# Gated delta-rule attention layer: inputs in three loads, another order in the gate setup, another PSUM bank for one projection

## The chip, the cores and the metric

The kernel runs on one core of a Trainium2 chip. Its time is the device time in microseconds (us) of one execution. Three executions of the kernel before gave 2420.01, 2421.88 and 2425.53 us, a median of 2421.88 us. The execution that the profiler recorded took 2422.48 us, of which the span from the first to the last instruction is 2420.5 us.

## The reference

Input: `x` of 2 sequences, 1024 tokens, 256 channels, all in 32-bit floats. First a gated delta-rule attention with 16 key heads and 32 value heads of 128 channels:

```python
mixed_qkv = silu(causal_depthwise_conv(x @ Wqkv.T, conv_w, 4 taps))
query, key_, value = split(mixed_qkv)          # 16, 16 and 32 heads of 128
beta = sigmoid(x @ Wb.T)                       # the write gate, one per token and value head
g = -exp(A_log) * softplus(x @ Wa.T + dt_bias) # the log decay, one per token and value head
# per token:
state = state * exp(g_t)
delta = (v_t - einsum(state, k_t)) * b_t
state = state + outer(k_t, delta)
out = einsum(state, q_t)
# then: RMS norm, times norm_w, times silu(x @ Wz.T), projected by Wout
x = layernorm(x + attention)
x = layernorm(x + x @ (weight * scale).T + bias)
```

## The kernel before

The recurrence is computed in chunks of 128 tokens. An item is one key head and one chunk, for both sequences and both value heads of the key head: four units. There are 16 x 8 = 128 items. Each engine runs its own stream of instructions, tied to the others by semaphores alone.

**Setup.** SyncE (SP) issues all loads on one queue. `xw` holds the transposed input: 8 chunks plus 3 repeated ones, 2882 KB; `wabs` holds Wb and Wa, 64 KB; `cst` holds constants (identity, triangles). Semaphore `in_x` counts the load of `xw`, `in_c` the five loads of constants, `wabs`, dt_bias, A_log and norm_w. TensorE (PE) waits for both and then multiplies every chunk by `wabs` (line 305: 32 instructions, 64 matmul records in the trace, into banks 0 and 1). VectorE (DVE) and ScalarE (ACT) make from the result the write gate (`eb`: copy of the raw values, exp, plus 1, reciprocal) and the log decay (`tt`, `ta`, `ea`, `la`: add dt_bias, absolute value, exp, ln, max with 0, add, times -exp(A_log)); semaphores `pre_d`, `pre_a` and `pre_p` count their steps. All these buffers are pieces of the tile `mp`, by which name the trace shows them. Then PE sums the decays along the tokens (lines 312 to 319: triangular and all-ones matrices), ACT takes five exponentials of the sums (line 553), and SP sends one copy of the sums to DRAM and back as broadcast rows (`gr`).

**Slots.** The work then runs in slots, each of which has a front part for item t+3 (projections q, k, v, z by line 338 and 424, convolution on DVE by line 754, l2 norm, the matrices `mp`), the solving of a triangular system for item t+2, a middle part for item t+1 (`quarters`, line 357), and a back part for item t. The first three slots (t = -3, -2, -1) fill this pipeline and have no back part; 128 turns of a loop body follow. The diagonal blocks of the triangular system are solved by GpSimd (POOL, lines 942 to 963): `mp` goes to DRAM (`m_rows`, line 249), comes back as 32 lanes of 16x16 blocks (line 261), GpSimd runs a chain of small subtractions, and the result goes over DRAM (`from_lanes`, line 256) into `tu` (line 269), for which PE waits ahead of `quarters`.

**PSUM.** There are 8 banks. In a slot the k projection uses bank 2, the q projection bank 4, the two v projections banks 1 and 2, z bank 4, the transposes of k and q bank 1, the products of k with k and q bank 4 (line 468), and the transposes of v bank 3. `project(g, n, done)` (line 335) computes projection n into bank g mod 8. The products in bank 4 are read by DVE in line 829 (`mp`, semaphore `d_mp`, four instructions), so the next q projection waits for `d_mp`. Line 820 (`kd`, semaphore `d_kd`) reads the transposes in bank 1. The first tap of each convolution is an ACT instruction that reads the projection's bank (`tap0`, line 567), the other three are DVE instructions.

Of the kernel before, what the change touches and what calls it, by code (L numbers as in the profile page):

```python
# [8 lines left out]
ACT = mybir.ActivationFunctionType  # L9
# [15 lines left out]
NX = NC + AHEAD  # L25
RING = 4
# [18 lines left out]
def build(nc, xwin, xtok, wall, wab, dtb, alog, normw, wout, fw, fscale, fbias, const, out):  # L45
    ctx = ExitStack()
    with ctx:
# [3 lines left out]
        def sem(name):  # L51
            return ctx.enter_context(nc.semaphore(name))
# [81 lines left out]
        in_x, in_w, in_c, in_wo = sem("in_x"), sem("in_w"), sem("in_c"), sem("in_wo")  # L134
        in_acc, lanes_in, lanes_via, blocks_out, blocks_via, outs, rows_via, rows_in, zeroed = (
# [61 lines left out]
        def _(sp):  # L197
            sp.dma_start(xw[:], xwin).then_inc(in_x, 16)
            sp.dma_start(cst[:], const).then_inc(in_c, 16)

            sp.dma_start(wabs[:], wab).then_inc(in_c, 16)
            sp.dma_start(rows[:, 0:NVH], dtb.broadcast_to([P, NVH])).then_inc(in_c, 16)
            sp.dma_start(rows[:, NVH:2 * NVH], alog.broadcast_to([P, NVH])).then_inc(in_c, 16)
            sp.dma_start(nw[:], normw).then_inc(in_c, 16)
# [11 lines left out]
            sp.wait_ge(pre_d, 17)  # L216
# [81 lines left out]
        def _(pe):  # L298

            pe.wait_ge(in_x, 16)  # L300
            pe.wait_ge(in_c, 16 * 5)
            for cb in range(NC * NB):
                c, b = divmod(cb, NB)
                for k in range(KT):
                    last = nc.tensor.matmul(  # L305
                        ps[cb // 8][:, (cb % 8) * 64:(cb % 8 + 1) * 64], xw[:, c, k, b, TAPS - 1:WIN],
                        wabs[:, k, :], start=k == 0, stop=k == KT - 1)
            last.then_inc(pre_p, 1)

            pe.wait_ge(pre_d, 13)  # L310
# [10 lines left out]
            def body(t, r, cx, loop):  # L321
# [43 lines left out]
                if steady and r == 1:  # L365

                    pe.wait_ge(in_w, loop[0] * 16 + loop[1] * 16 + 16)
                elif not steady and t == -AHEAD:
                    pe.wait_ge(in_w, 16)
                    pe.wait_ge(pre_a, 9)  # L370
                    pe.wait_ge(pre_d, 17)
                    pe.wait_ge(pre, 1)
# [3 lines left out]
                wait(pe, d_mp, 4 * m1)  # L376
                if do3:
                    pe.wait_ge(a_on, m3 + 1)
                project(4, 1, p_q)
                if do3:  # L380
# [25 lines left out]
                    pe.wait_ge(a_xl, m3 + 1)  # L406
                project(9, 2, p_v0)
# [11 lines left out]

                pe.wait_ge(d_cvq, m1 + 1)  # L420
# [118 lines left out]
        def _(act):  # L539

            act.wait_ge(in_c, 16 * 5)
            nc.scalar.activation(os_[:], bc(cst[:, C_ZERO:C_ZERO + P], 1, U), ACT.Copy).then_inc(a_on, 1)
            act.wait_ge(pre_d, 3)
            nc.scalar.activation(ea, ta, ACT.Exp, scale=-1.0).then_inc(pre_a, 1)
            act.wait_ge(pre_a, 1)
            nc.scalar.activation(la, ea, ACT.Ln, bias=1.0).then_inc(pre_a, 1)
            nc.scalar.activation(eb, tb, ACT.Exp, scale=-1.0).then_inc(pre_a, 1)
            nc.scalar.activation(nega, rows[:, NVH:2 * NVH], ACT.Exp).then_inc(pre_a, 1)
            for n, g, scale in ((2, 2, 1.0), (3, 3, 1.0), (4, 4, 1.0), (5, 5, -1.0), (6, 5, -2.0)):
                act.wait_ge(pre_p, 2 if n == 2 else 4)  # L550
                if n == 2:
                    act.wait_ge(pre_d, 16)
# [3 lines left out]
            def body(t, r, cx, loop):  # L556
# [29 lines left out]
                tap0(1, ckq[:, :, 1, :], 4, p_q, d_kq)  # L586
# [78 lines left out]
        def _(dve):  # L665
# [9 lines left out]
            dve.wait_ge(in_c, 16 * 5)  # L675
# [11 lines left out]

            for h in range(2):
# [16 lines left out]
            step(nc.vector.tensor_tensor(tt, tt, la, ALU.add))  # L705
            dve.wait_ge(pre_d, 7)
            dve.wait_ge(pre_a, 4)
            step(nc.vector.scalar_tensor_tensor(tt, tt, -1.0, bc(nega, 1, NC * NB), ALU.mult, ALU.mult))
            dve.wait_ge(pre_d, 8)
# [4 lines left out]

            dve.wait_ge(pre_d, 10)
            step(nc.vector.tensor_scalar(ghi, gall, SHIFT, None, ALU.add))
            dve.wait_ge(pre_d, 11)
            step(nc.vector.tensor_scalar(ghi, ghi, SHIFT, None, ALU.subtract))
            dve.wait_ge(pre_d, 12)
            step(nc.vector.tensor_tensor(glo, gall, ghi, ALU.subtract))  # L720
            for b in range(NB):
                src_b = eb.rearrange("p (c b) (k v) -> p b k c v", b=NB, v=NV)[:, b]
                step(nc.vector.tensor_copy(by_item(sc[:, 0:ITEMS, 1, NV * b:NV * b + NV]), src_b))
# [11 lines left out]
            def body(t, r, cx, loop):  # L735
# [7 lines left out]
                tiles = ((ckq[:, :, 0, :], 2, d_cvk), (ckq[:, :, 1, :], 4, d_cvq),  # L743
# [300 lines left out]
```

## Time and profile before

| | us |
|---|---|
| median of three executions | 2421.88 |
| profiled execution | 2422.48 |
| its span | 2420.5 |
| start to the first matmul | 15.49 |
| gate matmuls (line 305) | 13.90 |
| gates on DVE and ACT, PE idle | 15.10 |
| sums, exponentials, to the first projection | 9.76 |
| three filling slots, to 99.67 | 45.42 |
| loop, to about 2380 | 2280.3 |
| rest: last item, layer norms, last product | 40.5 |

Over the span TensorE is busy for 2342.5 us (97%), VectorE 2071.6 (86%), ScalarE 1806.6 (75%), GpSimd 1707.3 (71%). The chain of work that ended last is 91% TensorE, 4% ScalarE, 2% VectorE. A stage of this program is read by its own row: the averages are those of the loop, which takes 94% of the span, whereas in the first 54 us one engine at a time works. Matmuls of 32-bit floats appear as two records for each instruction.

### The profile page before, as it was taken

The page shows a single profiled execution, that of the slowest core. Times are in us where ns is not written, and L with a number is a line of the kernel's source. Part 1 is how long each engine was busy: PE and PEld are TensorE (multiplying, and loading weights), DVE is VectorE, ACT ScalarE, POOL GpSimd, SP SyncE. Part 2 cuts the span into 40 slices and gives each one's busy share as a digit, 9 for nine tenths or more (in the row PEclk, how much of TensorE's full clock was granted, in tenths as well). Part 3 has the DMA queues.
Part 4 walks back from the last instruction along what each step waited for, and adds up shares of the span by engine and source line. Part 5 has one row for each costly group of instructions (what it writes and reads, how often), then busy time and mean ns, then how long its engine had stood idle before and what let it go on. Part 6 is the DMA issues. An engine that isn't in the chain of part 4 may idle for free.

```text
span 2420.5 us, 79972 instructions
## 1 busy us (share of the span) xinstructions
PE 2342.5 (97%) x23918; PEld 1960.2 (81%) x23918; DVE 2071.6 (86%) x5470; ACT 1806.6 (75%) x6234; POOL 1707.3 (71%) x4565
## 2 busy tenths in 40 slices
PE   4799999999999999999999999999999999999996
PEld 3588888888888888888888888888888888888885
DVE  3788888888888888888888888888888888888888
ACT  1577777777777777777777777777777777777772
POOL 0677777777777777777777777777777777777774
PEclk9999999999999999999999999999999999999998
DMA  3122222212222221221222112221222212121121
GB/s 135 44 40 54 47 50 49 51 41 47 50 50 51 45 56 37 50 51 45 56 43 57 37 45 56 44 56 42 55 41 44 56 41 58 43 54 42 41 58 38
DMA packets 406620, 120.91 MB, mean 50 GB/s; under 512 B 307064, under 2 KB 384712, under 8 KB 406344
## 3 DMA queue, kind: packets, MB, share of 16 engines
q1 hardware_dynamic: 401992, 103.76, 19.5%
q10 hardware_dynamic: 4608, 16.91, 2.2%
q8 instruction: 9, 0.15, 0.0%
q14 instruction: 11, 0.09, 0.0%
HBM read 71.35 MB, written 44.90 MB: 48 GB/s over the span
## 4 chain that ended last, share of the span: by engine, by line
PE 91%; ACT 4%; DVE 2%; issue 1%; DMA 1%; POOL 1%; SPq 0%; POOLq 0%; DVEq 0%; ACTq 0%
PE bank L338 20%; PE bank L332 16%; PE bank L344 10%; PE bank L424 10%; PE bank L497 9%; PE bank L468 5%; PE bank L357 3%; ACT ys L572 3%; PE bank L401 3%; PE bank L416 3%; PE bank L482 3%; PE bank L389 3%; PE bank L452 2%; PE bank L489 2%; PE bank L305 1%
## 5 line engine op out<-in xcount | busy, mean ns | idle before, releaser
L959 POOL TENSOR_TENSOR tl<-tl,prod 32x14 f32<-32x14 f32 (+6 forms) x1820 | 530.1, 291 | 142.6
L955 POOL TENSOR_TENSOR prod<-lanes,tl 32x14 f32<-32x14 f32 (+6 forms) x1820 | 508.2, 279 | 132.5
L338 PE MATMUL bank<-xw,wh 128*128 (+1 forms) x2096 | 524.1, 392 | 8.7 <-DVE mp L829 4.5
L338 PEld LDWEIGHTS bank<-xw,wh 128*128 128x128 f32 x2096 | 388.8, 191 | 77.5 <-DVE mp L829 5.4
L754 DVE SCALAR_TENSOR_TENSOR cv<-bank,wh,cv 128x256 f32<-128x256 f32 x786 | 356.0, 481 | 94.4 <-ACT cv L567 89.6
L754 DVE SCALAR_TENSOR_TENSOR ckq<-bank,wh,ckq 128x256 f32<-128x256 f32 x786 | 344.4, 479 | 32.8 <-ACT ckq L567 17.0
L567 ACT ACTIVATE ckq<-bank,wh 128x256 f32<-128x256 f32 x262 | 124.3, 474 | 248.9 <-PE bank L338 248.9
L942 POOL TENSOR_TENSOR tl<-lanes,cst 32x256 f32<-32x256 f32 x130 | 109.3, 841 | 272.4 <-DMA lanes<-m_rows 272.4
L344 PE MATMUL bank<-state,kq 128*128 128x256 f32 x1024 | 278.1, 394 | 0.9
L424 PE MATMUL bank<-xw,wh 128*128 (+1 forms) x1048 | 260.9, 390 | 0.0
L497 PE MATMUL bank<-wo,og 128*128 128x256 f32 x1032 | 244.2, 379 | 0.9 <-DVE og L836 0.9
L829 DVE SCALAR_TENSOR_TENSOR mp<-bank,bp,dec 128x256 f32<-128x256 f32 x524 | 216.6, 476 | 0.0
L572 ACT ACTIVATE uf<-bank 64x256 f32<-64x256 f32 x512 | 194.0, 379 | 27.1 <-PE bank L390 20.9
L801 DVE SCALAR_TENSOR_TENSOR state<-state,si,bank 128x128 f32<-128x128 f32 x512 | 143.6, 342 | 82.3 <-PE bank L332 82.3
L424 PEld LDWEIGHTS bank<-xw,wh 128*128 128x128 f32 x1048 | 187.0, 188 | 30.7
L927 POOL TENSOR_TENSOR gm<-gr,cst 128x512 f32<-128x512 f32 x131 | 166.5, 1271 | 59.8 <-DMA gr<-g_rows 54.4
L567 ACT ACTIVATE cv<-bank,wh 128x256 f32<-128x256 f32 x262 | 124.2, 474 | 108.2 <-PE bank L338 108.2
L497 PEld LDWEIGHTS bank<-wo,og 128*128 128x128 f32 x1032 | 186.2, 190 | 21.1 <-issue 1.1
L344 PEld LDWEIGHTS bank<-state,kq 128*128 128x128 f32 x1024 | 174.2, 190 | 26.3 <-issue 4.4
L651 ACT ACTIVATE os<-os,rstd 128x128 f32<-128x128 f32 x512 | 163.6, 390 | 38.5 <-POOL rstd L952 38.5
L647 ACT ACTIVATE dec<-gm,si 128x128 f32<-128x128 f32 x524 | 167.0, 399 | 0.0
L332 PE MATMUL bank<-ys,mp 128*128 128x128 f32 x1024 | 148.3, 288 | 8.0
(135 smaller groups left out, 5529.5 us busy)
## 6 DMA issues: line engine op xcount, KB each, us to landing
gr<-g_rows SPq DMA_DIRECT2D x132, 256.0 KB, 3.2
m_rows<-mp SPq DMA_DIRECT2D x130, 256.0 KB
mp<-cst SPq DMA_DIRECT2D x1040, 4.0 KB, 1.8
tu<-from_lanes SPq DMA_DIRECT2D x1032, 8.0 KB, 1.7
wh<-wall ACTq DMA_DIRECT2D x16, 776.0 KB, 4.5
from_lanes<-tl SPq DMA_DIRECT2D x258, 32.0 KB
lanes<-m_rows SPq DMA_DIRECT2D x130, 32.0 KB, 1.9
wo<-wout ACTq DMA_DIRECT2D x16, 256.0 KB, 2.6
```

The lines of the kernel that those rows point to most:

```text
L332: last = nc.tensor.matmul(bank(g, U, P)[:, u], left(u), right(u), start=True, stop=True)
L338: last = nc.tensor.matmul(bank(g, NB, WIN), w[:, n, k, :], xw[:, cx, k, :, :], start=k == 0, stop=k == KT - 1)
L344: last = nc.tensor.matmul(bank(g, NB, 2 * P)[:, b], kq[:, r3, b, n, :], state[:, b].rearrange("p v d -> p (v d)"), start=True, stop=True)
L424: last = nc.tensor.matmul(zb[:, v], w[:, 4 + v, k, :], xw[:, cx, k, :, TAPS - 1:WIN], start=k == 0, stop=k == KT - 1)
L497: last = nc.tensor.matmul(bank(22, NB, HID)[:, b], og[:, NV * b + v], wo[:, v, :], start=v == 0, stop=v == NV - 1)
L567: nc.scalar.activation(dst, bank(g, NB, WIN)[:, :, 0:P], ACT.Copy, scale=taps[:, TAPS * n:TAPS * n + 1]).then_inc(a_tap, 1)
L572: nc.scalar.activation(dst, src, ACT.Copy, scale=scale).then_inc(done, 1)
L647: nc.scalar.activation(dec[:, u], gm[:, u], ACT.Exp, bias=si[:, r1, 0, u:u + 1]).then_inc(a_dec, 1)
L754: nc.vector.scalar_tensor_tensor(dst, bank(g, NB, WIN)[:, :, i:i + P], taps[:, TAPS * n + i:TAPS * n + i + 1], dst, ALU.mult, ALU.add).the ...
L829: nc.vector.scalar_tensor_tensor(mp[:, r1, u], bank(20, 4, P)[:, 2 * (u // NV):2 * (u // NV) + 2], bp[:, u:u + 1], bc(dec[:, u], 1, 2), AL ...
L955: nc.gpsimd.tensor_tensor(part, bc(lanes[:, j, j + 1:], 2, j), bc(tl[:, 0, j, 0:j], 1, n), ALU.mult).then_inc(g_step, 1)
L959: nc.gpsimd.tensor_tensor(tl[:, 0, j + 1:, 0:j], tl[:, 0, j + 1:, 0:j], part, ALU.subtract).then_inc(g_step, 1)
```

## The change

1. The load of `xw` is made in three parts (chunks 0 to 1, 2 to 4, 5 to 10: 524, 786 and 1572 KB) with a semaphore each, and `wabs` is issued ahead of them, with a semaphore of its own. `cst` is issued after dt_bias and A_log. PE's gate matmuls wait for `wabs` and the first part, and for the other parts at chunks 2 and 5; DVE, ACT and PE's sums wait for `in_c`, now four loads.
2. In the setup DVE adds dt_bias first, copies the raw write gate after the absolute value, goes on with the log decay as soon as the logarithm is there, and makes "plus 1", the reciprocal and the copies of the write gate only after it has served the matmuls of the sums. ACT takes exp(A_log) at the start. The counts of `pre_d` and `pre_a` follow.
3. In the three filling slots the q projection goes to bank 6 (in the loop bank 4 stays), its wait for `d_mp` moves to the z projection, and the first v projection waits for `d_kd`.

```diff
+XPARTS = (slice(0, 2), slice(2, 5), slice(5, NX))
...
-            sp.dma_start(xw[:], xwin).then_inc(in_x, 16)
-            sp.dma_start(cst[:], const).then_inc(in_c, 16)
-
-            sp.dma_start(wabs[:], wab).then_inc(in_c, 16)
+            sp.dma_start(wabs[:], wab).then_inc(in_ab, 16)
+            for part, s in zip(XPARTS, (in_x, in_x1, in_x2)):
+                sp.dma_start(xw[:, part], xwin[:, part]).then_inc(s, 16)
             sp.dma_start(rows[:, 0:NVH], dtb.broadcast_to([P, NVH])).then_inc(in_c, 16)
             sp.dma_start(rows[:, NVH:2 * NVH], alog.broadcast_to([P, NVH])).then_inc(in_c, 16)
+            sp.dma_start(cst[:], const).then_inc(in_c, 16)
             sp.dma_start(nw[:], normw).then_inc(in_c, 16)
...
-            sp.wait_ge(pre_d, 17)
+            sp.wait_ge(pre_d, 14)
...
             pe.wait_ge(in_x, 16)
-            pe.wait_ge(in_c, 16 * 5)
+            pe.wait_ge(in_ab, 16)
             for cb in range(NC * NB):
                 c, b = divmod(cb, NB)
+                if cb == NB * XPARTS[1].start:
+                    pe.wait_ge(in_x1, 16)
+                if cb == NB * XPARTS[2].start:
+                    pe.wait_ge(in_x2, 16)
...
-            pe.wait_ge(pre_d, 13)
+            pe.wait_ge(pre_d, 12)
+            pe.wait_ge(in_c, 16 * 4)
...
-                wait(pe, d_mp, 4 * m1)
-                if do3:
+                if do3:
+                    pe.wait_ge(d_mp, 4 * m1)
                     pe.wait_ge(a_on, m3 + 1)
-                project(4, 1, p_q)
+                project(4 if do3 else 6, 1, p_q)
...
+                else:
+                    wait(pe, d_kd, m1)
                 project(9, 2, p_v0)
...
+                if not do3:
+                    wait(pe, d_mp, 4 * m1)
                 pe.wait_ge(d_cvq, m1 + 1)
                 zb = bank(12, U, P).rearrange("p (b v) i -> p v b i", b=NB)
...
             nc.scalar.activation(os_[:], bc(cst[:, C_ZERO:C_ZERO + P], 1, U), ACT.Copy).then_inc(a_on, 1)
+            nc.scalar.activation(nega, rows[:, NVH:2 * NVH], ACT.Exp).then_inc(pre_a, 1)
             act.wait_ge(pre_d, 3)
             nc.scalar.activation(ea, ta, ACT.Exp, scale=-1.0).then_inc(pre_a, 1)
-            act.wait_ge(pre_a, 1)
+            act.wait_ge(pre_a, 2)
             nc.scalar.activation(la, ea, ACT.Ln, bias=1.0).then_inc(pre_a, 1)
+            act.wait_ge(pre_d, 4)
             nc.scalar.activation(eb, tb, ACT.Exp, scale=-1.0).then_inc(pre_a, 1)
-            nc.scalar.activation(nega, rows[:, NVH:2 * NVH], ACT.Exp).then_inc(pre_a, 1)
...
             for h in range(2):
-                ab = ps[h][:].rearrange("p (m n) -> p m n", m=8)
-                nc.vector.tensor_tensor(tt[:, 8 * h:8 * h + 8], ab[:, :, NVH:2 * NVH], bc(rows[:, 0:NVH], 1, 8), ALU.add)
-                last = nc.vector.tensor_copy(tb[:, 8 * h:8 * h + 8], ab[:, :, 0:NVH])
+                last = nc.vector.tensor_tensor(tt[:, 8 * h:8 * h + 8], ab[h][:, :, NVH:2 * NVH], bc(rows[:, 0:NVH], 1, 8), ALU.add)
             step(last)
...
-
-            dve.wait_ge(pre_a, 4)
-            step(nc.vector.tensor_scalar(eb, eb, 1.0, None, ALU.add))
-            dve.wait_ge(pre_d, 4)
-            step(nc.vector.reciprocal(eb, eb[:]))
-
+            for h in range(2):
+                last = nc.vector.tensor_copy(tb[:, 8 * h:8 * h + 8], ab[h][:, :, 0:NVH])
+            step(last)
+            dve.wait_ge(pre_d, 3)
             step(nc.vector.tensor_scalar(tt, tt, 0.0, None, ALU.max))
+            dve.wait_ge(pre_d, 5)
+            dve.wait_ge(pre_a, 3)
+            step(nc.vector.tensor_tensor(tt, tt, la, ALU.add))
...
             dve.wait_ge(pre_p, 3)
+            dve.wait_ge(pre_a, 4)
             step(nc.vector.tensor_copy(early[:, 1024:1536], ps[6][:]))
+            step(nc.vector.tensor_scalar(eb, eb, 1.0, None, ALU.add))
+            dve.wait_ge(pre_d, 15)
+            step(nc.vector.reciprocal(eb, eb[:]))
+            dve.wait_ge(pre_d, 16)
+            for b in range(NB):
+                src_b = eb.rearrange("p (c b) (k v) -> p b k c v", b=NB, v=NV)[:, b]
+                step(nc.vector.tensor_copy(by_item(sc[:, 0:ITEMS, 1, NV * b:NV * b + NV]), src_b))
```

The taps on ACT and DVE read bank 6 in the filling slots, as the q projection writes it. Three places show how the instructions stand; `x2` is a count, and in brackets are the semaphores that an instruction waits for.

TensorE at the start of the program, before (line 305 are the gate matmuls, line 312 the first sum):

```order
L305 MATMUL bank<-wabs,xw 128x64 [waits in_c,in_x]
L305 MATMUL bank<-wabs,xw 128x64 x31
L312 MATMUL bank<-mp,cst 128x512 [waits pre_dve]
L314 MATMUL bank<-cst,mp 128x128 x4
L316 MATMUL bank<-mp,cst 128x512
```

and now (line 311 are the gate matmuls, line 319 the first sum):

```order
L311 MATMUL bank<-wabs,xw 128x64 [waits in_ab,in_x]
L311 MATMUL bank<-wabs,xw 128x64 x7
L311 MATMUL bank<-wabs,xw 128x64 [waits in_x1]
L311 MATMUL bank<-wabs,xw 128x64 x11
L311 MATMUL bank<-wabs,xw 128x64 [waits in_x2]
L311 MATMUL bank<-wabs,xw 128x64 x11
L319 MATMUL bank<-mp,cst 128x512 [waits in_c,pre_dve]
```

The order is the same; the first matmul waits for two loads in place of six, and 8 and 20 matmuls later there is a wait for another part.

VectorE in the setup, before, from its first instruction after the gate matmuls:

```order
L690 TENSOR_TENSOR mp<-bank,rows 128x256 [waits pre_pe]
L691 COPY mp<-bank 128x256
L690 TENSOR_TENSOR mp<-bank,rows 128x256
L691 COPY mp<-bank 128x256
L694 TENSOR_SCALAR mp<-mp 128x512 [waits pre_dve]
L696 TENSOR_TENSOR mp<-mp 128x512 [waits pre_dve]
L699 TENSOR_SCALAR mp<-mp 128x512 [waits pre_act]
L701 RECIPROCAL mp<-mp 128x512 [waits pre_dve]
L703 TENSOR_SCALAR mp<-mp 128x512
L705 TENSOR_TENSOR mp<-mp 128x512 [waits pre_dve]
L708 SCALAR_TENSOR_TENSOR mp<-mp 128x512 [waits pre_act,pre_dve]
L713 COPY mp<-mp 128x128x2 [waits pre_dve]
```

and now, from the same instruction:

```order
L702 TENSOR_TENSOR mp<-bank,rows 128x256 [waits pre_pe]
L702 TENSOR_TENSOR mp<-bank,rows 128x256
L705 TENSOR_SCALAR mp<-mp 128x512 [waits pre_dve]
L707 TENSOR_TENSOR mp<-mp 128x512 [waits pre_dve]
L709 COPY mp<-bank 128x256 x2
L712 TENSOR_SCALAR mp<-mp 128x512 [waits pre_dve]
L715 TENSOR_TENSOR mp<-mp 128x512 [waits pre_act,pre_dve]
L717 SCALAR_TENSOR_TENSOR mp<-mp 128x512 [waits pre_dve]
L722 COPY mp<-mp 128x128x2 [waits pre_dve]
```

The two copies moved behind the absolute value, and "plus 1" (line 699 before) and the reciprocal (701 before) stand no longer between the absolute value and the decay's sum; now they are lines 736 and 738, behind the copy from bank 6 (line 735).

TensorE at the turn from the first filling slot to the second, with bank numbers, before (lines 468 and 482 end a slot, 338 and 424 are projections):

```order
L468 MATMUL bank4<-kq 128x256
L482 MATMUL bank3<-cst,vch 128x128 [waits dve_v]
L482 MATMUL bank3<-cst,vch 128x128 x3
L338 MATMUL bank2<-xw,wh 128x262 [waits dve_cv1]
L338 MATMUL bank2<-xw,wh 128x262
L338 MATMUL bank4<-xw,wh 128x262 [waits dve_mp]
L338 MATMUL bank4<-xw,wh 128x262
L338 MATMUL bank1<-xw,wh 128x262 x2
L338 MATMUL bank2<-xw,wh 128x262 [waits dve_cvk]
L338 MATMUL bank2<-xw,wh 128x262
L424 MATMUL bank4<-xw,wh 128x2x128 [waits dve_cvq]
```

and now (345 and 435 are the projections):

```order
L493 MATMUL bank3<-cst,vch 128x128 x3
L345 MATMUL bank2<-xw,wh 128x262 [waits dve_cv1]
L345 MATMUL bank2<-xw,wh 128x262
L345 MATMUL bank6<-xw,wh 128x262 x2
L345 MATMUL bank1<-xw,wh 128x262 [waits dve_kd]
L345 MATMUL bank1<-xw,wh 128x262
L345 MATMUL bank2<-xw,wh 128x262 [waits dve_cvk]
L345 MATMUL bank2<-xw,wh 128x262
L435 MATMUL bank4<-xw,wh 128x2x128 [waits dve_cvq,dve_mp]
```

The q projection (third pair) follows the k projection with no wait of its own; the first v projection waits for `kd`, and z for `mp`.

## Rows read from the trace of the kernel before

**Rows 1.** Busy time by stage; columns: stretch, length, busy engines, PEclk, DMA share, GB/s
```profile
15.49:29.39 13.90, 13.88 (x64) 13.69 (x64) 1.17 (x5) 0.52 (x1) 0.00 (x0) 1.00 0.49 198
29.39:44.49 15.10, 0.00 (x0) 0.00 (x1) 10.08 (x17) 4.57 (x6) 0.00 (x0) 1.00 0.00 0
44.49:54.25 9.76, 7.45 (x19) 4.06 (x19) 1.87 (x7) 2.66 (x5) 0.00 (x0) 1.00 0.20 54
...
69.24:93.69 24.45, 14.22 (x57) 10.59 (x57) 17.45 (x41) 10.90 (x33) 15.52 (x44) 0.92 0.19 42
93.69:99.67 5.98, 5.98 (x77) 4.92 (x78) 2.29 (x8) 3.44 (x15) 4.57 (x19) 0.50 0.08 8
99.67:2380.00 2280.33, 2268.54 (x23569) 1901.37 (x23567) 1993.57 (x5269) 1772.01 (x6145) 1666.82 (x4485) 1.00 0.22 48
```
**Rows 2.** Chain that ended last, first part: start, length, what
```profile
3.57 11.78 DMA nw<-normw
```
**Rows 3.** DMA issues by tile, first 110 us: count, KB, us to landing
```profile
xw<-xwin SPq DMA_DIRECT2D x1, 2882.0 KB, 9.8
...
wabs<-wab SPq DMA_DIRECT2D x1, 64.0 KB, 10.2
```
**Rows 4.** The same on the whole run's page
```profile
wh<-wall ACTq DMA_DIRECT2D x16, 776.0 KB, 4.5
...
wo<-wout ACTq DMA_DIRECT2D x16, 256.0 KB, 2.6
```
**Rows 5.** SyncE in order of time: start, length, what
```profile
0.76 0.41 SPq L198 DMA_DIRECT2D xw<-xwin  x1
```
**Rows 6.** Weight loads, lines 305 and 317: ns min/median/max, first, last start
```profile
L305 PEld LDWEIGHTS bank<-wabs,xw x64: 287/333/333, 15.5 to 28.9; 128*128 128x128 f32 x64
L317 PEld LDWEIGHTS bank<-mp,cst x2: 190/190/191, 48.8 to 49.2; 128*128 128x128 f32 x2
```
**Rows 7.** Setup in order of time; in brackets the idle time before and its releaser
```profile
15.38 1.19 DVE L678 COPY tu<-cst 64x256 f32<-64x256 f32 x4 [11.50 <-DMA nw<-normw]
...
29.41 0.42 DVE L690 TENSOR_TENSOR mp<-bank,rows 128x256 f32<-128x256 f32 x1 [12.65 <-PE bank L305]
29.75 0.41 DVE L691 COPY mp<-bank 128x256 f32<-128x256 f32 x1
...
30.86 0.43 DVE L694 TENSOR_SCALAR mp<-mp 128x512 f32<-128x512 f32 x1
...
33.99 0.63 ACT L546 ACTIVATE mp<-mp 128x512 f32<-128x512 f32 x1
...
37.17 3.35 DVE L701 RECIPROCAL mp<-mp 128x512 f32<-128x512 f32 x1
...
40.84 0.69 DVE L705 TENSOR_TENSOR mp<-mp 128x512 f32<-128x512 f32 x1
...
44.49 2.08 PE L312 MATMUL bank<-mp,cst 128*128 128x512 f32 x2 [15.12 <-DVE mp L720]
...
48.31 0.69 DVE L728 COPY mp<-bank 128x512 f32<-128x512 f32 x1 [1.02 <-PE bank L314]
...
51.97 2.07 ACT L553 ACTIVATE sc<-bank 128x512 f32<-128x512 f32 x4 [3.98 <-PE bank L319]
```
**Rows 8.** Filling slots in order of time
```profile
67.58 1.65 DVE L829 SCALAR_TENSOR_TENSOR mp<-bank,bp,dec 128x256 f32<-128x256 f32 x4
...
69.28 2.04 PE L338 MATMUL bank<-xw,wh 128*128 128x262 f32 x8 [2.19 <-DVE mp L829]
...
70.98 0.48 DVE L754 SCALAR_TENSOR_TENSOR ckq<-bank,wh,ckq 128x256 f32<-128x256 f32 x1 [0.84 <-ACT ckq L567]
...
73.59 0.84 POOL L942 TENSOR_TENSOR tl<-lanes,cst 32x256 f32<-32x256 f32 x1 [4.94 <-DMA lanes<-m_rows]
...
84.92 0.84 POOL L963 TENSOR_TENSOR tl<-tl,cst 32x256 f32<-32x256 f32 x1
...
93.69 0.37 PE L357 MATMUL bank<-tu,mp 64*64 64x64 f32 x2 [3.75 <-issue]
```

More of the change, by code:

```diff
@@ L134, in build @@
         in_x, in_w, in_c, in_wo = sem("in_x"), sem("in_w"), sem("in_c"), sem("in_wo")
+        in_ab, in_x1, in_x2 = sem("in_ab"), sem("in_x1"), sem("in_x2")
         in_acc, lanes_in, lanes_via, blocks_out, blocks_via, outs, rows_via, rows_in, zeroed = (
@@ L370, in body @@
                     pe.wait_ge(pre_a, 9)
-                    pe.wait_ge(pre_d, 17)
+                    pe.wait_ge(pre_d, 14)
                     pe.wait_ge(pre, 1)
@@ L551, in _ @@
                 if n == 2:
-                    act.wait_ge(pre_d, 16)
+                    act.wait_ge(pre_d, 13)
                 nc.scalar.activation(sc[:, 0:ITEMS, n, :], ps[g][:].rearrange("p (m u) -> p m u", u=U),
@@ L585, in body @@
                 tap0(0, ckq[:, :, 0, :], 2, p_k, d_kq)
-                tap0(1, ckq[:, :, 1, :], 4, p_q, d_kq)
+                tap0(1, ckq[:, :, 1, :], 4 if do3 else 6, p_q, d_kq)
                 if do3:
@@ L674, in _ @@
             nc.vector.memset(eps[:], L2_EPS)
-            dve.wait_ge(in_c, 16 * 5)
+            dve.wait_ge(in_c, 16 * 4)
             for e in range(2):
@@ L685, in step @@
                 ins.then_inc(pre_d, 1)
+            ab = [ps[h][:].rearrange("p (m n) -> p m n", m=8) for h in range(2)]
             for h in range(2):
-                ab = ps[h][:].rearrange("p (m n) -> p m n", m=8)
-                nc.vector.tensor_tensor(tt[:, 8 * h:8 * h + 8], ab[:, :, NVH:2 * NVH], bc(rows[:, 0:NVH], 1, 8), ALU.add)
-                last = nc.vector.tensor_copy(tb[:, 8 * h:8 * h + 8], ab[:, :, 0:NVH])
+                last = nc.vector.tensor_tensor(tt[:, 8 * h:8 * h + 8], ab[h][:, :, NVH:2 * NVH], bc(rows[:, 0:NVH], 1, 8), ALU.add)
             step(last)
@@ L696, in _ @@
             step(nc.vector.tensor_tensor(ta, ta, tt, ALU.max))
[L698 to L701 removed]
+            for h in range(2):
+                last = nc.vector.tensor_copy(tb[:, 8 * h:8 * h + 8], ab[h][:, :, 0:NVH])
+            step(last)
+            dve.wait_ge(pre_d, 3)
             step(nc.vector.tensor_scalar(tt, tt, 0.0, None, ALU.max))
+            dve.wait_ge(pre_d, 5)
+            dve.wait_ge(pre_a, 3)
+            step(nc.vector.tensor_tensor(tt, tt, la, ALU.add))
             dve.wait_ge(pre_d, 6)
[L705 removed]
+            step(nc.vector.scalar_tensor_tensor(tt, tt, -1.0, bc(nega, 1, NC * NB), ALU.mult, ALU.mult))
             dve.wait_ge(pre_d, 7)
[L707 to L709 removed]
             by_item = lambda ap: ap.rearrange("p (k c) v -> p k c v", k=KH)
@@ L713, in _ @@
                 step(nc.vector.tensor_copy(by_item(gall[:, :, NV * b:NV * b + NV]), src_g))
+            dve.wait_ge(pre_d, 9)
+            step(nc.vector.tensor_scalar(ghi, gall, SHIFT, None, ALU.add))
             dve.wait_ge(pre_d, 10)
-            step(nc.vector.tensor_scalar(ghi, gall, SHIFT, None, ALU.add))
+            step(nc.vector.tensor_scalar(ghi, ghi, SHIFT, None, ALU.subtract))
             dve.wait_ge(pre_d, 11)
-            step(nc.vector.tensor_scalar(ghi, ghi, SHIFT, None, ALU.subtract))
-            dve.wait_ge(pre_d, 12)
             step(nc.vector.tensor_tensor(glo, gall, ghi, ALU.subtract))
-            for b in range(NB):
-                src_b = eb.rearrange("p (c b) (k v) -> p b k c v", b=NB, v=NV)[:, b]
-                step(nc.vector.tensor_copy(by_item(sc[:, 0:ITEMS, 1, NV * b:NV * b + NV]), src_b))
             dve.wait_ge(pre_p, 2)
@@ L766, in body @@
                     dve.wait_ge(pre, 1)
-                    dve.wait_ge(pre_d, 19)
+                    dve.wait_ge(pre_d, 20)
                     dve.wait_ge(rows_via, 32)
```

4 lines of the change are left out of this document (2 added, 2 removed).

## The prediction

> **What bounds the kernel now.** I read the busy times by stage first. The reader is to see that the loop (99.67 to 2380) keeps TensorE busy for 2268.5 of 2280.3 us, and that ahead of it are stages in which one engine works or none: 13.9 us of gate matmuls, 15.1 us in which TensorE does nothing, 9.8 us of sums and exponentials [rows 1]. Every part of the change lies in these first 99.67 us. Next the chain of waits: the first matmul is released by the last of the constant loads, issued at 3.57 and landed 11.78 us later, at 15.35 [rows 2]. Then the loads (the big one takes 9.8 us, and the small one of `wabs`, issued behind it, 10.2 [rows 3]: the queue is served in order), the setup in order of time [rows 7], and the filling slots in order of time [rows 8]. So in the setup the path is: constants, gate matmuls, VectorE and ScalarE, sums, exponentials, first projection at 54.25. I work out three moments: the end of the gate matmuls (T, now 29.39), the first sum (Q, now 44.49), and the step from the fill into the loop.
>
> **Loads in parts, T.** An issue takes 0.41 us, with its gap 0.45 [rows 5], so the first part is issued at 0.76 + 0.45 = 1.21. Later in the run 256 KB take 2.6 us and 776 KB 4.5 us [rows 4], or 0.0037 us per KB; 524 KB come to 2.6 + 268 x 0.0037 = 3.6 us, and `wabs` ahead (64 KB) adds 0.2: landed at 5.0. The matmul follows a landing by 0.14 (15.35 to 15.49), so it starts at 5.1. Bounds: at the pace of the whole load (9.8 x 524 / 2882 = 1.8 us) 3.1; with the 4.5 us of the 776 KB load and some wait 6.1. The stage keeps its 13.9 us if no later part is late. Between the 776 and the 2882 KB load a KB costs 5.3 / 2106 = 0.0025 us: the second part lands at 5.0 + 2.0 = 7.0, and is needed after 16 of 64 records at 0.217 us, at 8.6; the third lands at 11.0 and is needed after 40, at 13.8. Both are in time. T = 5.1 + 13.9 = 19.0, against 29.39: **10.4 us saved** (9.4 to 12.4).
>
> What is late next is VectorE. It still waits for the constants, of which the total ahead of norm_w is the same, so they are there at about 15.4 as before; its copies of the identity take 1.19 us from 15.38 [rows 7] and a small fill follows, so it is ready at 16.8, 2.2 us before T. That margin covers the moved `cst` load.
>
> The pace of this stage needs care. PEclk shows 1.00 for it [rows 1], but its weight loads take 333 ns, where the same load takes 190 ns at 48.8 [rows 6]. I read that as TensorE at the lower level, 1.2 GHz, for all of the 13.9 us, the column having no record yet. The matmuls are the same, so I keep 13.9 us. The page "TensorE: Matmul & The Clock Gate" of the Trainium skill says, in "What's actually happening", that the low clock is the default and that activity releases it. This case's weight loads agree with the first half and not with the second in this stage.
>
> **The order of the gates, Q minus T.** Before, the line-694 step starts 30.86 - 29.39 = 1.47 after T, behind four instructions at a pace of 0.34 (29.41 to 29.75). Two of them, the copies, go behind it: 1.47 - 0.67 = 0.80. From there through absolute value, exp and table load to the end of the logarithm is unchanged: 33.99 + 0.63 = 34.62, or 3.76 after 30.86, so T + 4.56. The adding of the two halves of the softplus now follows at T + 4.60 instead of at 40.84. From it to the first sum is unchanged: 44.49 - 40.84 = 3.65. Q = T + 8.25, against 15.10 [rows 1, 7]: **6.85 us saved**. That is the two copies 0.67, and 6.2 us between 34.62 and 40.84, in which stood the write gate's table load and exp, exp(A_log), "plus 1", the reciprocal (3.35) and the max. What moves and where it is hidden: the two copies and the max (about 1.1 us) run on VectorE while ScalarE makes the logarithm (T + 2.0 to T + 4.56); the write gate's table load and exp (1.9 us, 34.63 to 36.6 before) run on ScalarE beside the decay's chain and are done at T + 6.5, ahead of Q and of the copy from bank 6 that now waits for them. "Plus 1", reciprocal and copies of the write gate are 0.4 + 3.35 + 0.5 = 4.3 us on VectorE, behind the copy from bank 6, which ended at 49.00 or Q + 4.5; they are done at Q + 8.9. The first projection waits for the last exponential, 51.97 + 2.07 = 54.04 or Q + 9.55 [rows 7]. Hidden with 0.65 to spare; uncovered by that much it would cost the rest one for one. SyncE, which waits for the copy from bank 6, is served at the same Q + 4.5 because the reciprocal stands behind it. Bounds for the step: 5.9 to 7.0 saved.
>
> So the fill starts at 19.0 + 8.25 + 9.76 = 37.0 instead of 54.25.
>
> **The q projection's bank.** The first slot waits for neither `d_mp` nor `d_kd`, so it gains nothing. In the second, TensorE stood 2.19 us for `mp` ahead of the q projection and VectorE then 0.84 us for the first tap [rows 8]; the 0.84 goes, and what ran behind it moves up by as much; the new wait for `kd` is shorter than the old for `mp`, as VectorE makes `kd` first. But that isn't what ends last. The first slot's `mp` ends at 69.23. From it hang the transfer to DRAM and back, GpSimd's solving from 73.59 to 84.92 + 0.84 = 85.76, and two more transfers; the `quarters` at 93.69 wait for the last of these, TensorE having stood still for 3.75 us [rows 8]. That is 24.45 us [rows 1] of SyncE and GpSimd on which no projection acts. The slots two and three finish earlier and the standing still grows. Value: 0. Bounds: a gain of 2 x 2.19 = 4.4 if the wait at 93.69 is after all TensorE's own work, a loss of 1 if VectorE's shifted work slows GpSimd's small steps.
>
> **The clock in the fill.** The stage 93.69 to 99.67 ran at a granted 0.50 (1.2 GHz), after TensorE had stood still [rows 1, 8]. It will again. A longer low stretch or a shorter one in the sums or here moves the end by at most half of 5.98, 3 us; I take 0.
>
> **Sum.** 10.4 + 6.85 + 0 = 17.25 us. Against the profiled execution, 2422.48 - 17.25 = 2405.2; that execution was 0.6 above the median, so 2404.6. The loop and the end aren't touched.
>
> **Rivals.**
> 1. The parts don't land one by one: the engines work on all at once and the first is complete with the last. For it: nothing in the rows shows two parts of one tile. Against: `wabs` took as long as the big load ahead of it. Then the first matmul is at about 10.9, T = 24.8, 4.6 + 6.85 = 11.4 saved: 2410.5.
> 2. VectorE becomes the bound of T, since the constants come later than 17.6, say at 20 (more transfers, `cst` behind two slow row loads): it is ready at 21.4, 2.4 less: 2407.0. The page "DMA: Bandwidth & Descriptors" (section "Measured (HBM→SBUF, 128 partitions, SWDGE, issued from GpSimd)") speaks against cutting loads: "Batch DMAs to ≥1 MiB". As an estimate from its floor of 0.67 us a transfer, two more loads delay the constants by 1.3 us, which leaves 0.9 of the 2.2 us margin.
> 3. TensorE rises to 2.4 GHz within the gate matmuls. The stage would be 13.9 x 190 / 333 = 7.9 us, T by TensorE 13.0, but VectorE is ready only at 16.8: 2.2 more saved, 2402.4. Against it: all 64 loads before were slow. It is what the second half of the clock page's rule would give.
> 4. The fill pays: the bank saves the 4.4 us, 2400.2. Against it: GpSimd's chain.
> 5. The end is slower. Entered with other distances between SyncE, GpSimd and TensorE, a turn of the loop gets longer, say since `quarters` waits in each turn. From 17.25 / 128 = 0.135 us a turn the change loses; 0.2 us would be 25.6 - 17.25 = 8.3 slower, 2430. Against it: the turns are bound by TensorE (99.5% busy), whose order of instructions in the loop is the same.
>
> **Chances.** Forecast 0.74, rival 1 0.08, rival 2 0.06, rival 3 0.03, rival 4 0.07, rival 5 0.02. The range: T's bounds are -2.0 and +1.0, the clock moves the end by up to 3 either way, and the runs shown lie within 5.5 of each other; together 2400.5 to 2409.5, which leaves out most of rivals 1, 4 and 5. A measurement of this kernel tells some 0.2% from no change, 4.8 us, so faster begins below 2417.0. All cases but the last are there: faster 0.96, same 0.02, slower 0.02.
>
> **What would show it.** In the profile after: first gate matmul at about 5.1 and no wait before chunks 2 and 5; T about 19, with VectorE released by TensorE, not by a load; weight loads still 333 ns; first sum at T + 8.25; the reciprocal over before the last exponential; first projection near 37; no wait for `mp` ahead of the q projection but a longer stand before `quarters`, 24.45 us after the first slot's `mp`; the loop 2280 us long. The forecast is wrong if the first part lands after 7, if the constants come after 17.6, or if the loop's length moves by more than a few us.

## The result, and the profile after

The changed kernel takes 2405.35 us (median of four executions, 2404.56 to 2405.75) against 2422.7 us for the kernel before on the same chip (2420.01 to 2425.53): 17.35 us less, ratio 0.9930 with a 95% interval of 0.9918 to 0.9942. The forecast was 2404.6. In the profiled executions the span went from 2420.5 to 2403.9 us, 16.6 us less.

The busy times of the kernel after by stage; columns as in [rows 1]: stretch, length, then TensorE, its weight loads, VectorE, ScalarE and GpSimd, PEclk, DMA share, GB/s. The stretches end at the same events as before, with two exceptions: before, the first state product of the loop starts at 99.47, not at 99.67 as [rows 1] has it, and the ends at 2380 and 2363 are cuts at round times, not events.

```profile
0.00:5.19 5.19, 0.00 (x1) 0.00 (x1) 2.62 (x7) 1.28 (x1) 0.20 (x4) 1.00 0.57 183
5.19:19.11 13.92, 13.92 (x64) 13.73 (x64) 1.28 (x5) 0.75 (x2) 0.00 (x0) 1.00 0.81 313
19.11:27.45 8.34, 0.00 (x0) 0.00 (x0) 6.30 (x14) 4.46 (x5) 0.00 (x0) 1.00 0.52 218
27.45:38.24 10.79, 8.48 (x18) 4.38 (x19) 5.70 (x9) 2.66 (x5) 0.00 (x0) 1.00 0.18 49
38.24:53.24 15.00, 11.29 (x47) 9.12 (x48) 11.57 (x30) 6.72 (x21) 3.52 (x4) 0.89 0.13 37
53.24:77.81 24.57, 12.55 (x52) 9.62 (x50) 17.16 (x41) 10.52 (x33) 15.61 (x46) 0.87 0.21 42
77.81:82.67 4.86, 4.86 (x76) 3.90 (x77) 1.18 (x5) 3.43 (x15) 3.76 (x15) 0.63 0.08 9
82.67:2363.00 2280.33, 2268.48 (x23570) 1902.85 (x23568) 1995.24 (x5272) 1769.42 (x6145) 1663.49 (x4487) 1.00 0.22 48
```

The events themselves are in the rows of the loop's state products (line 344 before, line 351 after; ns of one, first and last start):

```profile
L344 PE MATMUL bank<-state,kq x1024: 379/379/551, 99.5 to 2360.4; 128*128 128x256 f32 x171
```

```profile
L351 PE MATMUL bank<-state,kq x1024: 378/379/484, 82.7 to 2343.7; 128*128 128x256 f32 x171
```

Set beside [rows 1], the table is the account of the change. The first matmul starts 10.3 us earlier. The gate matmuls take the same 13.9 us. The stage in which TensorE stands still has shrunk from 15.10 to 8.34. The stage from the first sum to the first projection got 1.03 longer (9.76 to 10.79), and the one from `quarters` to the first state product 0.92 shorter (5.78 to 4.86). The 24.45 us of GpSimd and SyncE are 24.57. The loop takes 2260.9 us from its first to its last state product before and 2261.0 after.

The loads of the kernel after (KB, us from issue to landing):

```profile
xw<-xwin SPq DMA_DIRECT2D x1, 1572.0 KB, 9.6
...
xw<-xwin SPq DMA_DIRECT2D x1, 786.0 KB, 5.4
...
xw<-xwin SPq DMA_DIRECT2D x1, 524.0 KB, 3.9
```

They land one behind the other: issued 0.45 apart from 1.22 on, at 5.1, 7.1 and 11.7. The setup in order of time, with the idle time ahead of an instruction and its releaser in brackets:

```profile
5.19 13.92 PE L311 MATMUL bank<-wabs,xw 128*128 128x64 f32 x64 [5.19 <-DMA xw<-xwin]
...
16.27 1.19 DVE L690 COPY tu<-cst 64x256 f32<-64x256 f32 x4 [12.39 <-DMA nw<-normw]
...
17.52 0.13 DVE L691 MEMSET sc<- 128x84 f32 x1
19.14 0.76 DVE L702 TENSOR_TENSOR mp<-bank,rows 128x256 f32<-128x256 f32 x2 [1.49 <-PE bank L311]
...
23.06 0.63 ACT L558 ACTIVATE mp<-mp 128x512 f32<-128x512 f32 x1
...
23.80 0.69 DVE L715 TENSOR_TENSOR mp<-mp 128x512 f32<-128x512 f32 x1 [1.71 <-ACT mp L558]
...
27.45 2.08 PE L319 MATMUL bank<-mp,cst 128*128 128x512 f32 x2 [8.35 <-DVE mp L729]
...
32.34 3.35 DVE L738 RECIPROCAL mp<-mp 128x512 f32<-128x512 f32 x1
...
35.73 0.50 DVE L742 COPY sc<-mp 128x256 f32<-128x256 f32 x2
35.97 2.06 ACT L565 ACTIVATE sc<-bank 128x512 f32<-128x512 f32 x4 [5.01 <-PE bank L326]
```

The gate matmuls run as one block: neither later part was waited for. VectorE waited 1.49 us for TensorE, not for a load. The sum of the decay follows the logarithm at once (23.06 + 0.63 to 23.80), where in [rows 7] it stood at 40.84 behind the reciprocal. The reciprocal now ends at 35.7, inside the wait for the exponentials, which end at 38.03.

TensorE at the end of the fill:

```profile
50.95 2.82 PE L345 MATMUL bank<-xw,wh 128*128 128x262 f32 x12
...
69.55 1.89 PE L435 MATMUL bank<-xw,wh 128*128 128x256 f32 x8
77.81 0.37 PE L364 MATMUL bank<-tu,mp 64*64 64x64 f32 x2 [6.37 <-issue]
```

The wait of 2.19 us for `mp` ahead of the q projection is gone (twelve records in one run, where [rows 8] has it in front of eight of them), and TensorE stands for 6.37 us ahead of `quarters` in place of 3.75: what the new bank saved is stood out there.

### The profile page after: what moved, and what is told of

Read it like the earlier page. It is cut to its first block, busy times and chain, and to the rows that moved or that the text cites. A ratio compares the mean times of both kernels' runs of the same rounds, so it can differ in the third digit from the quotient of the medians.

```text
span 2403.9 us, 79978 instructions
## 1 busy us (share of the span) xinstructions
PE 2341.5 (97%) x23918; PEld 1961.4 (82%) x23918; DVE 2073.8 (86%) x5470; ACT 1804.0 (75%) x6234; POOL 1703.7 (71%) x4565
## 4 chain that ended last, share of the span: by engine, by line
PE 91%; ACT 4%; DVE 2%; issue 1%; POOL 1%; DMA 0%; SPq 0%; POOLq 0%; DVEq 0%; ACTq 0%
PE bank L345 20%; PE bank L339 16%; PE bank L351 10%; PE bank L435 10%; PE bank L508 9%; PE bank L479 5%; PE bank L364 3%; ACT ys L584 3%; PE bank L408 3%; PE bank L425 3%; PE bank L493 3%; PE bank L396 3%; PE bank L463 2%; PE bank L500 2%; PE bank L311 1%
```

## The experiments

The three numbered parts of the change, here called edits 1 to 3, were run alone first. In these runs the kernel before took 2421.93 us.

**The loads alone.** The kernel before with edit 1.

> The kernel before with edit 1 alone (loads in parts, wabs first, cst behind the row loads; order of the gates and banks as before). Theory: the edits act one behind the other on one path, so their gains add up. Gate matmuls start at 5.2 and end at 19.1, the first sum comes 15.1 later (34.2), the loop is entered 10.3 us earlier: 10.3 us less than before, about 2412.4. Rival (the parts gain by what the clock does later, or the setup of DVE covers part of it): under 9 or over 12 us less.

2412.32 us, ratio 0.9958 (0.9942 to 0.9975), 9.6 us less. The gate matmuls ran from 5.71 to 19.63 and the first sum came at 34.75, 15.12 behind. The first part took 4.4 us to land here, not 3.9, which is 0.5 of the 0.7 us that are missing from the 10.3.

**The order of the gates alone.** Edit 2 on one load of `xw`:

> The kernel before with edit 2 alone (order of the gates; one load of xw, q projection in bank 4). Theory: gate matmuls at 15.49 to 29.39 as before, first sum 8.3 later, at 37.7, and the rest moves by 6.8 us: about 2415.9. Rival (the reciprocal, now behind the copy from bank 6, holds back the first projection by a microsecond or more): under 5.8 us less.

2415.11 us, ratio 0.9973 (0.9961 to 0.9984), 6.8 us less as expected; first sum at 36.90, 8.35 after T. The moved reciprocal holds nothing back: the work behind it on VectorE ended at 45.66, 0.56 us before the last exponential.

**The bank alone.** Edit 3 on the kernel before:

> The kernel before with edit 3 alone (q projection in bank 6 in the filling slots). Theory: slots two and three of the fill end earlier on TensorE, which then stands longer ahead of the quarters; the quarters start 24.5 us after the end of the first slot's mp as before, and the time is the same within 0.5 us: 2422.7. Rival (the fill ends on TensorE's own work): 2 to 4 us less.

2421.78 us, ratio 0.9998 (0.9988 to 1.0008). The interval alone would allow a gain of up to 2.9 us; the trace tells more closely. Its TensorE ahead of `quarters`:

```profile
84.98 1.15 PE L338 MATMUL bank<-xw,wh 128*128 128x262 f32 x4 [1.14 <-DVE ckq L758]
85.97 1.89 PE L428 MATMUL bank<-xw,wh 128*128 128x256 f32 x8
94.23 0.37 PE L357 MATMUL bank<-tu,mp 64*64 64x64 f32 x2 [6.37 <-issue]
```

The second slot's `mp` came 12.73 us after the first's, where it took 13.66 before, so the edit does what it says. But `quarters` came 24.34 us after the first slot's `mp`, and TensorE stood for the same 6.37 us as in the kernel after: the edit moved `quarters` by 0.1 us. The three parts add up to 9.6 + 6.8 + 0.15 = 16.6 of the 17.35 us, within what single medians tell.

**One load, own semaphores.** From the kernel after:

```diff
-            for part, s in zip(XPARTS, (in_x, in_x1, in_x2)):
-                sp.dma_start(xw[:, part], xwin[:, part]).then_inc(s, 16)
+            sp.dma_start(xw[:], xwin).then_inc(in_x, 16)
...
-                if cb == NB * XPARTS[1].start:
-                    pe.wait_ge(in_x1, 16)
-                if cb == NB * XPARTS[2].start:
-                    pe.wait_ge(in_x2, 16)
```

> The kernel after with xw in one load, still behind wabs and with its own semaphore apart from the constants: tells how much of edit 1 is the cutting and how much the separate semaphores. Theory: xw lands at 0.8 + 0.4 + 9.8 = 11.0, gate matmuls 11.1 to 25.0, all behind moves by 5.9: about 2411.3, so that of the 10.3 us the cutting is 5.9 and the semaphores 4.4. Rival (the constants at 16.2 and VectorE's copies until 17.65 already bound part of it): less than 5 us more than the kernel after.

2410.70 us, 5.35 more than the kernel after; gate matmuls from 10.78 to 24.70, 5.6 later. So of what the loads bring, a bit over half is the cutting. The rest, some 4 us, is that TensorE no longer waits for constants that its gate matmuls don't read, and that `wabs`, which they do read, is loaded first: before, it landed at 11.9 (1.68 + 10.2), behind `xw`. The two were not run apart.

**GpSimd's solving cut short.** To see what ends the fill, the chain that the prediction named was shortened. In the kernel after:

```diff
-                    for j in range(1, BLK - 1):
+                    ends = BLK - 1 if steady else 5
+                    for j in range(1, ends):
```

with the last subtraction adding the left-out counts to `g_step`. The second kernel has edit 3 undone as well.

> The kernel after with GpSimd's triangular solving cut from 14 to 4 steps for the two items solved in the fill (their blocks are then incomplete, so the output is not the reference's). Takes some 6.9 us out of each of those chains. Theory: the fill ends on GpSimd and SyncE, so the quarters start earlier, up to the next bound, which is SyncE waiting for the second slot's mp ahead of from_lanes: mp at 66.3 + 0.4 + the 8.3 us from there to the quarters = 75.0 instead of 77.8, 2.8 us less: 2402.6. Rival (TensorE's own work ends the fill): no change, 2405.3.

> The same cut of GpSimd's solving, with the q projection back in bank 4 in the fill (output not the reference's, as above). Theory: with the cover gone, the 0.9 us by which the bank brings the second slot's mp forward shows: 0.9 us more than with bank 6, 2403.5, whereas with the full solving it was nothing. Rival (the bank never matters): the same time as with bank 6.

The output of these kernels lacks the steps left out. `quarters` came at 74.64 and 74.38, 8.4 us after the end of the second slot's `mp` (66.22 and 66.02), where 8.3 were expected; counted from the first slot's `mp` that is 22.3 and 22.0 us, in the kernel after 24.6. Thus the fill did end on GpSimd's chain, and behind it the next bound is the second slot's `mp`. But the time was 2409.41 and 2410.82 us, more than the kernel after. It was lost in the loop (below). What the bank is worth with the cover gone stays open: the `mp` of the second slot came 13.84 (bank 6) and 13.59 us (bank 4) after the first, against 13.03 in the kernel after, since TensorE's low clock fell into the slot differently in each.

**Only the first item's solving cut.** To tell what makes the loop longer:

> The kernel after with GpSimd's solving cut to 4 steps for the first item alone (its blocks are incomplete, the output is not the reference's); the second item is solved in full. With both cut the quarters came 3.2 us earlier, yet the loop took 2271.5 us between its first and last state product where it takes 2261.0. Theory: that was the state in which the loop was entered, GpSimd's second item having been solved early. Here the quarters come at about 75 and the loop is 2261 again: 2402.6. Rival (any earlier quarters put the loop into the slower course): a loop of 2268 or more, 2408 or more.

2439.40 us, 34 more than the kernel after, though `quarters` came at 73.49, 21.3 us after the first slot's `mp`. My theory is wrong: the second item was solved in full and the loop is longer than ever. The rival's numbers came true (a loop of 2268 or more, 2408 or more), but this profile shows a cause other than early `quarters`. The loop's state products (line 351) here, first and last start:

```profile
L351 PE MATMUL bank<-state,kq x1024: 379/379/483, 78.2 to 2376.4; 128*128 128x256 f32 x171
```

2298.2 us from first to last, against 2261.0 in the kernel after. The waits of GpSimd between 300 and 1400 us (us in total, times, longest), after:

```profile
POOL tl L956 <- DMA lanes<-m_rows: 129.2, 62, 2.2
POOL rstd L966 <- DVE var L829: 17.5, 62, 0.6
```

and here:

```profile
POOL tl L957 <- DMA lanes<-m_rows: 86.0, 45, 2.2
POOL nkr L933 <- issue: 67.6, 16, 4.7
```

A new wait, for nothing that the profile shows, stands ahead of line 933 sixteen times in 61 turns, that is once in each lap of four turns, at the loop's first instruction. In order of time, the last instruction of one lap and the first of the next:

```profile
656.77 0.84 POOL L979 TENSOR_TENSOR tl<-tl,cst 32x256 f32<-32x256 f32 x1
661.60 0.70 POOL L933 TENSOR_TENSOR nkr<-tq,half 128x2 f32<-128x2 f32 x1 [3.99 <-issue]
```

The DMA queues of the pages (packets, MB), after and here:

```profile
q8 instruction: 9, 0.15, 0.0%
q14 instruction: 11, 0.09, 0.0%
```

```profile
q14 instruction: 166, 1.36, 0.2%
q8 instruction: 9, 0.15, 0.0%
```

Instruction packets on queue 14 went from 11 to 166, in all three kernels with shortened solving. Between 300 and 1400 us the trace of the kernel after has none of them, and this one has 76, about five in each lap; two of these fall into the wait shown above, at 657.7 to 658.7 and 659.7 to 660.7. The three kernels had instructions taken out of GpSimd's program ahead of its loop, 20 here and 40 in the other two, and nothing changed within it. I read this as GpSimd loading its loop's code anew in every lap since the loop lies elsewhere. The extra packets, some of them inside the wait, and the wait at the head of each lap are shown; that the place of the code decides was not tried by itself (by filling the gap with other instructions, for instance), and why the wait is twice as long here as in the other two stays open. The wait was 4.2 us a lap here (67.6 in 16), of which 37.2 / 32 = 1.2 us a lap lengthened the loop; the rest was taken up by time in which GpSimd would have waited for `lanes` (129.2 us in the kernel after, 86.0 here). In the first of the other two it was 2.1 us (31.7 in 15, by the same view), and their loops were 2271.5 and 2269.0 us long.

**Dense matmuls ahead of the gates.** The gate stage ran at the low clock before and after, so the clock was tried. In the kernel after:

```diff
+            pe.wait_ge(d_s, 1)
+            busy = state[:].rearrange("p b v d -> p (b v d)")
+            for _ in range(4):
+                nc.tensor.matmul(ps[7][:], busy[:, 0:P], busy, start=True, stop=True)
             pe.wait_ge(in_x, 16)
```

> The kernel after with four matmuls of 128x512 ahead of the gate matmuls, on a tile of zeros, from 1.5 us on; their result is not used. At 1.2 GHz they take 6.8 us, to 8.3. Tells whether TensorE's clock rises and holds during the gate matmuls. If it does (weight loads of 190 ns): gates 8.3 to 16.2, VectorE ready at 17.65, T 1.5 us earlier, 2403.9. If the clock falls back or never rises (333 ns): T at 22.2, 3.1 us more, 2408.5.

2403.27 us (2402.77 to 2403.43), 2.1 less than the kernel after. The gates' weight loads here, and those of the kernel after (ns, min/median/max):

```profile
L315 PEld LDWEIGHTS bank<-wabs,xw x64: 190/192/192, 7.4 to 14.7; 128*128 128x128 f32 x64
```

```profile
L311 PEld LDWEIGHTS bank<-wabs,xw x64: 289/333/338, 5.2 to 18.6; 128*128 128x128 f32 x64
```

All 64 take 190 to 192 ns: the stage took 7.25 us in place of 13.92 and ended at 15.05. VectorE was ready only at 17.1, so of the 4.1 us by which TensorE was earlier 2.0 came through, and the first sum was at 25.45. The kernel after was not run again beside this one, and the intervals of the two ratios overlap (0.9903 to 0.9936 here, 0.9918 to 0.9942 there), so it is the trace with its earlier first sum that shows the gain.

**With the constants out of the way.** On top of that, the loads of dt_bias and A_log (the row loads) go to ScalarE's queue, the copies of the identity and of the zeros move behind the gates, and four more dense matmuls stand between gates and sums:

```diff
-            sp.dma_start(rows[:, 0:NVH], dtb.broadcast_to([P, NVH])).then_inc(in_c, 16)
-            sp.dma_start(rows[:, NVH:2 * NVH], alog.broadcast_to([P, NVH])).then_inc(in_c, 16)
...
+            act.dma_start(rows[:, 0:NVH], dtb.broadcast_to([P, NVH])).then_inc(in_r, 16)
+            act.dma_start(rows[:, NVH:2 * NVH], alog.broadcast_to([P, NVH])).then_inc(in_r, 16)
+            act.wait_ge(in_r, 32)
...
+            for _ in range(4):
+                nc.tensor.matmul(ps[7][:], busy[:, 0:P], busy, start=True, stop=True)
```

> As the kernel with the four matmuls ahead, with four more between gates and sums, dt_bias and A_log loaded on ScalarE's queue with a semaphore of their own, and the identity copies of VectorE and the zero copy of ScalarE moved behind, so that VectorE is not the bound of T. If the clock holds in the gates: T about 16.2, sums in 5.3 instead of 8.5 us, together 6 us less: 2399.4. If it is low in the gates and high in the sums: T at 22.2, 3.1 more and 3.2 less: 2405.3.

2403.0 us, from 2399.68 to 2407.0 over four executions, wider than any other kernel. Now TensorE had to wait for the third part (0.87 us, to 12.59), its granted clock fell to 1.2 GHz at 14.8, the gates ended at 16.03, and the clock fell again at 25.0, after TensorE had stood for 3.7 us ahead of the sums, which took 7.1 us. That is neither of my two cases, but between them.

**The rows alone.** The same without dense matmuls:

> The kernel after with only the row loads on ScalarE's queue and the identity and zero copies moved behind; no dense matmuls. Theory: T is set by TensorE (19.1), VectorE's readiness at 17.65 had slack, so nothing is gained: 2405.4. Rival (the constants were in the way): 1 us or more less.

2406.51 us, 1.2 more than the kernel after. The gate matmuls started at 6.88, 1.7 us later: `wabs` took 3.4 us to land in place of 1.9, the first part 5.6 in place of 3.9. I read this as the row loads, issued at the same time on the second queue, slowing them. VectorE was ready at 7.2 and then waited 13.6 us for TensorE. So the constants were not in the way, and moving the row loads only delays the first part.

**Dense matmuls up to the sums.** Three more of them, let go one group at a time by VectorE's progress, once on the kernel with eight dense matmuls and moved row loads, and once with the same eight but loads and copies as in the kernel after:

```diff
+            for at, n in ((6, 2), (9, 1)):
+                pe.wait_ge(pre_d, at)
+                for _ in range(n):
+                    nc.tensor.matmul(ps[7][:], busy[:, 0:P], busy, start=True, stop=True)
             pe.wait_ge(pre_d, 12)
```

> As the kernel with eight dense matmuls and the row loads on ScalarE's queue, plus three more dense matmuls in the idle time ahead of the sums (two after the decay's sum, one after the second rearranging copy). There the clock had fallen at 25.9 after 3.7 us of standing still, and the sums took 7.1 us. If the three keep it at 2.4 GHz: sums in 5.5 us, 1.6 us less, 2401.4. If it falls all the same: 2403.0.

> The kernel after with the four dense matmuls ahead of the gates, four behind them and the three paced ones; loads and copies as in the kernel after. T by TensorE 15.1, but VectorE is ready only at 17.1, Q 25.45 as with four dense matmuls alone; the sums at 2.4 GHz take 5.5 instead of 8.2 us: 2403.3 - 2.7 = 2400.6. If the clock falls before the sums: 2403.3.

2402.52 us (2399.78 to 2402.72) and 2402.70 us (2401.61 to 2404.07). The expectation of the first puts the fall of the clock ahead of the sums at 25.9; in that trace it is at 25.0. The sums did run at 2.4 GHz: 5.45 and 5.35 us from first to last, where the kernel after takes 8.48. But only part of it was left at the end. In the first, the first slot took 15.99 us from its first projection to its last `mp`, not 15.00 (its first twelve projection records alone took 4.58 us in place of 2.89). In the second, the added matmuls ran at the low clock and over the time that was free:

```profile
23.32 4.54 PE L325 MATMUL bank<-state 128*128 128x512 f32 x6 [4.84 <-DVE mp L725]
...
25.48 0.69 DVE L739 TENSOR_TENSOR mp<-mp 128x512 f32<-128x512 f32 x1
...
27.70 1.02 PE L329 MATMUL bank<-mp,cst 128*128 128x512 f32 x2
```

VectorE's last step ends at 26.17, and the first sum starts at 27.70, 1.5 us late behind the matmuls that were to help it.

All four kernels with dense matmuls lie between 2402.5 and 2403.3 us, 2.1 to 2.8 us under the kernel after, in other rounds with the same kernel before (2421.95 to 2422.39). The kernel with four matmuls ahead of the gates and nothing else has the narrowest spread. The intervals of these four overlap each other, so which of them is best is not shown.

## Why the prediction was right

1. **T.** Forecast: first part landed at 5.0, matmul at 5.1, T 19.0. Measured: 5.1, 5.19, 19.11. Pricing the first part by loads of other sizes, which ran on ScalarE's queue [rows 4], held to 0.1 us (3.6, and 0.2 for `wabs` ahead of it, against 3.9); in the run with the loads alone it took 4.4. The second part was as forecast (7.0, 7.1), the third 0.7 late (11.0, 11.7), far from its due time of 13.8. Against rival 1, one load puts T 5.6 us later; the parts come in order.
2. **VectorE's margin.** Forecast 2.2 us, measured 1.49. The constants came at 16.2, not 15.4, since this term was sized by "the same bytes ahead" alone. The last of them, `nw`, took 11.8 us to land both times, but was issued 0.84 later (4.41, not 3.57), behind two more loads. With `xw` in one load and the moved order kept, VectorE had them again at 15.4:

```profile
15.44 1.19 DVE L685 COPY tu<-cst 64x256 f32<-64x256 f32 x4 [11.57 <-DMA nw<-normw]
```

So the delay comes with the two more loads rather than with the moved order. One landing tells little, though: this copy starts at 14.5 to 15.7 in the three kernels with the old loads, and at 15.7 to 17.3 in the seven with three parts and the row loads on SyncE's queue. At 17.3, in the run with the loads alone, it left VectorE 1.0 us ahead of TensorE: rival 2 was nearer than I gave it. The Trainium skill's page "DMA: Bandwidth & Descriptors" (section on measured HBM→SBUF transfers) asks for transfers of 1 MiB and more; my estimate from its floor was 1.3 us of delay, and 0.8 us was measured. The delay cost nothing here, and the two smaller parts bought 5.35 us, so in this setup the rule was outweighed by when the first matmul can start.

3. **Q minus T.** Forecast 8.25, measured 8.34, and 8.35 with the edit alone. The 4.3 us of the write gate were hidden; they ended at 36.2, 1.8 us before the last exponential, where 0.65 was forecast, since the sums took longer (0.56 in the run with edit 2 alone, whose sums took 7.2 us).
4. **Sums.** Forecast the same 9.76 us, measured 10.79. The low clock lasted through line 323 and half of 324 (1061 ns a record where 592 is the fast time), while before only line 312, 314 and half of 316 had it. The 1.03 us are inside the 3 us that I had allowed for the clock.
5. **Bank.** Forecast 0, measured 0.15 us with an interval that holds 0 and reaches from 2.9 us less to 1.9 more, with the longer stand ahead of `quarters` that was named. The first slot's `mp` to `quarters`: 24.45 forecast, 24.57, 24.34 with the edit alone. Cutting GpSimd's steps took 2.3 to 3.3 us out of this stretch, which shows that chain as the bound.
6. **Into the loop.** Forecast unchanged (5.98 in the prediction's row, 5.78 to the first state product itself), 4.86 measured: here the clock came back earlier, and this gave back most of what the sums had taken. The first turn of the loop was 18.67 us against 18.13, so 0.5 of the 0.9 us was lost again there.
7. **Loop.** 2260.9 us before and 2261.0 after, from the first to the last state product.

The sum by stages is 10.3 + 6.8 - 1.0 - 0.1 + 0.9 - 0.2 (loop and end) = 16.7 us, to rounding the 16.6 between the spans, where 17.25 was forecast. Two clock terms of about 1 us each had opposite signs; that they nearly cancelled is luck, and the range had room for either. That the medians differ by 17.35 is nearer to the forecast than the spans are, and is luck too: against the 2421.93 us of the kernel before in the next runs it would be 16.6. For rival 3, TensorE stayed at 1.2 GHz in the gates (333 ns), as before. Rival 5 didn't come about in the changed kernel, but a loop that gets longer by a change outside it did in three of the experiments, by a mechanism that I had not named.

## What to carry to other kernels

Read a serial setup by its moments and ask of each wait what the waiting instruction really reads: some 4 us of the gain were a semaphore that counted too much and a small input that stood behind a large one, 5 cutting the load, and 7 moving work off the path that nothing on it needed. A saving inside a pipeline's fill counts only if the engine it helps is the one that ends the fill; look at who releases the last wait. And when a kernel with a long loop changes outside the loop, compare the loop's length first, and the instruction queues of the page beside it.

## What the runs showed of the hardware

- PEclk shows 1.00 in a stretch ahead of the first clock record. The gate stage and the first sums ran at 1.2 GHz all the same: weight loads of 333 ns, where 190 is the fast time. Durations of one known instruction tell it. The Trainium skill's page "TensorE: Matmul & The Clock Gate" (section "What's actually happening") names the low level as the default, which agrees.
- 13.9 us of gate matmuls without a gap did not raise the clock (weight loads of 289 to 338 ns). After 6.5 us of 128x512 matmuls it was at 2.4 GHz and the same gate matmuls ran at 192 ns a weight load to their end. The rule of the same page of the Trainium skill that activity releases the clock thus agrees with the second case and not with the first.
- GpSimd may load its loop's code again in each lap: 166 instruction packets instead of 11, 76 instead of none between 300 and 1400 us, a wait of 2.1 to 4.2 us at the head of each lap of four turns, and in the worst case 34 us of the kernel, after 20 instructions had been left out ahead of the loop.
- With two small loads issued at the same time on a second queue, loads of the first landed later, in three kernels: `wabs` after 3.4 to 3.5 us instead of 1.9, and the first part after 5.4 to 5.6 instead of 3.9.
